# Which side of the SiLU that reorders tokens carries the stride: its write or its read

### What does this kernel compute?

```python
xr, gate = jnp.split(x @ W_in.T, 2, axis=-1)          # 2 x 1024 channels
xr = xr + t_emb[:, None, :]
xc = conv_general_dilated(xr.transpose(0, 2, 1), W_conv, (1,), [(3, 0)], feature_group_count=d_inner, ...) + b_conv
xc = silu(xc).transpose(0, 2, 1)
xn = layernorm(xc) * ln_g + ln_b
Bm, Cm, dt = split(xn @ W_xproj.T, 3)
dt = tanh(dt @ W_dt.T + b_dt) * 0.01
Ad = 1.0 + dt * -tanh(A_log)
Bd = Bm * minimum(norm(xn), 1.0)
def step(h, ...):                                     # 1024 steps, state (4, 16, 1024)
    h = clip(h * ad + bd * xt, -10.0, 10.0)
    yt = einsum('bd,bdh->bh', ct, h)
y = ys + D * xn
x = x + y * silu(gate) @ W_out.T
```

### What does the change do?

The SiLU visits the same elements in another order. Before, it walked its input from front to back and each result went 64 elements away from the one before it, or back. Now its output is walked from front to back, and the input is read at a step of two elements, first the even ones of 128 tokens and then the odd ones. Each result lands in the same place as before. It runs 64 times, twice for each chunk.

```diff
             def silu(c, quad, total):
 
                 act.wait_ge(conv_done[quad], c + 1)
-                act.activation(xc[:, 4 * quad:4 * quad + 4, :].rearrange("p a (r q) -> p a q r", r=2),
-                               total[:, :].rearrange("p (a q r) -> p a q r", a=4, r=2), ACT.Silu).then_inc(silu_done, 1)
+                act.activation(xc[:, 4 * quad:4 * quad + 4, :].rearrange("p a (r q) -> p a r q", r=2),
+                               total[:, :].rearrange("p (a q r) -> p a r q", a=4, r=2), ACT.Silu).then_inc(silu_done, 1)
```

### Where does the old version spend its time?

How to read it: one execution, slowest core, us unless ns; L and a number is a source line. 1 busy time by engine, 2 the same in 40 slices (tenths; PEclk the granted TensorE clock), 3 DMA queues, 4 the chain that set the end, 5 groups by cost and what they waited for, 6 DMA issues and landing times.

```text
span 1610.4 us, 32264 instructions
## 1 busy us (share of the span) xinstructions
PE 1478.4 (92%) x9824; PEld 900.2 (56%) x9824; DVE 1345.3 (84%) x2492; ACT 979.4 (61%) x2471; POOL 910.1 (57%) x793
## 2 busy tenths in 40 slices
PE   5478999989999999999999999998999899998884
PEld 4465656656555565655556565555666555654331
DVE  2228999979899898988989798988989799999993
ACT  3566766656667566656776566766667576674100
POOL 2345577646666665656667565664766566666111
PEclk8779999989999999999999999998999999999986
DMA  5212333332323333332333333233333323333300
GB/s 186 53 37 60 74 73 69 76 80 58 70 64 74 74 61 80 75 69 49 74 78 66 72 75 69 64 69 69 63 73 78 78 51 69 70 74 75 67 14 20
DMA packets 159975, 110.78 MB, mean 69 GB/s; under 512 B 74864, under 2 KB 142704, under 8 KB 159744
## 3 DMA queue, kind: packets, MB, share of 16 engines
q1 hardware_dynamic: 159872, 109.73, 30.3%
HBM read 32.10 MB, written 8.39 MB: 25 GB/s over the span
## 4 chain that ended last, share of the span: by engine, by line
DVE 54%; PE 26%; issue 13%; ACT 4%; DVEq 1%; POOL 1%; DMA 0%; SPq 0%; POOLq 0%; ACTq 0%
DVE w L889 28%; DVE g L894 23%; PE b_bank L338 8%; PE y_ps L378 4%; PE xb L363 3%; ACT taps L617 3%; PE o_ps L415 3%; PE o_ps L401 2%; PE a_bank L338 2%; PE a_bank L354 1%; PE o_ps L394 1%; DVE u L813 1%; DVEq L888 0%; DMA w_in_s<-w_in_d 0%; PE b_bank L426 0%
## 5 line engine op out<-in xcount | busy, mean ns | idle before, releaser
L889 DVE SCALAR_TENSOR_TENSOR w<-g,par,xb 128x512 f32<-128x512 f32 x1024 | 765.5, 748 | 135.9 <-PE xb L363 41.0
L894 DVE TENSOR_SCALAR g<-w 128x512 f32<-128x512 f32 x1024 | 524.1, 512 | 25.8
L338 PEld LDWEIGHTS b_bank<-x_t,w_in_s 128*128 128x128 f32 x2048 | 258.5, 198 | 91.5 <-issue 79.1
L617 ACT ACTIVATE taps<-b_bank,vec_s 128x128 f32<-128x128 f32 x1024 | 271.3, 414 | 51.4 <-PE b_bank L338 51.4
L338 PE MATMUL b_bank<-x_t,w_in_s 128*128 128x128 f32 x2048 | 284.8, 288 | 15.5 <-ACT taps L617 10.9
L378 PE MATMUL y_ps<-g,cw 128*32 128x512 f32 x2048 | 280.4, 620 | 6.3 <-DVE g L894 6.2
L401 PE MATMUL o_ps<-w_out_s,yg 128*128 128x512 f32 x512 | 278.4, 640 | 3.4 <-POOL yg L926 3.4
L363 PE MATMUL xb<-xs,uw 64*128 64x512 bf16 x1024 | 227.7, 441 | 56.0 <-DVE w L889 55.0
L221 POOL TENSOR_TENSOR cv<-taps 128x512 f32<-128x512 f32 x61 | 73.7, 1208 | 309.2 <-ACT xc L607 290.5
L363 PEld LDWEIGHTS xb<-xs,uw 64*128 64x128 bf16 x1024 | 73.2, 139 | 252.3 <-DVE w L889 160.3
L918 POOL TENSOR_TENSOR y_sum<-y_sum,d_xn 128x512 f32<-128x512 f32 x64 | 89.3, 1396 | 178.5 <-ACT y_sum L584 178.5
(11 more groups left out here) (105 smaller groups left out, 1670.5 us busy)
## 6 DMA issues: line engine op xcount, KB each, us to landing
xs<-parts SPq DMA_DIRECT2D x512, 128.0 KB
x_in<-x_d SPq DMA_DIRECT2D x32, 256.0 KB
x_gin<-x_d SPq DMA_DIRECT2D x32, 256.0 KB
uw<-u_turned SPq DMA_DIRECT2D x512, 4.0 KB
x_res<-x_d SPq DMA_DIRECT2D x32, 256.0 KB
out_d<-o_sb SPq DMA_DIRECT2D x32, 256.0 KB
w_in_s<-w_in_d SPq DMA_DIRECT2D x4, 512.0 KB, 7.5
w_in_s<-w_in_d SPq DMA_DIRECT2D x1, 2048.0 KB, 11.3
```

The lines of the kernel that those rows point to most:

```text
L338: mm = pe.matmul(bank[:, TOK * s:TOK * s + TOK], w_in_s[:, c, col0 + chan(jh):col0 + chan(jh) + P], src[:, c, :], start=(c == 0), stop=(c ...
L617: last = act.activation(taps[quad][:, d, tap, :, HIST:HIST + T], b_bank[:, TOK * d:TOK * d + TOK].rearrange("p (b t) -> p b t", b=B), ACT. ...
L889: dve.scalar_tensor_tensor(out=w[:, :], in0=g[:, (t - 1) % RING, :], scalar=par[kp][:, 0, t:t + 1], in1=xb[t % XB][:, :], op0=ALU.mult, op ...
L894: dve.tensor_scalar(g[:, t % RING, :], w[:, :], LIM, -LIM, ALU.min, ALU.max).then_inc(clipped, 1)
```

### How fast was the old version?

| | before |
|---|---|
| time, median of 3 | 1611.79 us |
| profiled execution, its own time | 1612.18 us |
| its span | 1610.4 us |
| TensorE (PE) busy | 1478.4 us, 92% |
| VectorE (DVE) busy | 1345.3 us, 84% |
| ScalarE (ACT) busy | 979.4 us, 61% |
| GpSimd (POOL) busy | 910.1 us, 57% |
| mean granted TensorE clock | 0.951 |

### Did it help?

Run time went up by 0.64%.

The changed kernel is slower: 1620.04 us (median of 13 runs, 1611.91 to 1630.51) against 1611.63 us (median of 13, 1604.66 to 1614.73), a ratio of 1.0064 with a 95% interval of 1.0041 to 1.0088 (the two medians alone give 1.0052). Three executions far above the others, 1672.0 and 3389.66 us of the kernel before and 1777.03 us of one experiment, count in no ratio. The profiled execution took 1617.71 us, 2.3 us less than the median, its span 1615.9 us.

The account below looks back on a forecast made before the run. The prediction took VectorE's scan and TensorE's ordered list together to bound the steady part. From 1611.8 us it took 2.5 for the filling and 1 for the indirect term, giving 1608.3 us, range 1601 to 1613.

Parts of the forecast that it names:

- The SiLU's own time: The changed ScalarE SiLU, run 64 times, falls from 1135 ns to about 0.60 us, the scattered write costing 0.54 us.
- ScalarE's slack in the scan: In the scan chunks ScalarE has slack, so none of the 35 us of ScalarE time saved shortens the kernel directly.
- The filling: Pipeline filling, 46.32 to 119.5 us: the chain of waits passes through five SiLUs, 5 x 0.5 = 2.5 us gained.
- The indirect term: GpSimd's later work in each chunk moves 0.5 us forward, changing its overlap with VectorE's clips: 1 us gain, several either way.
- the scan's 3 us of idle at the chunk's end: VectorE's scan idles 3 us where the second SiLU's transposes start, ended by TensorE's broadcast and not by the SiLU.
- The strongest way to the other side: GpSimd meets more clips, 0.15 us more in each of 28 chunks (4 us), and the strided read saves nothing: about 1615.

Follow-up runs that it names:

- run 64: Not a follow-up run: the text says only that the changed SiLU runs 64 times, twice for each chunk; no time or ratio belongs to this name.

### Why was the prediction wrong?

The main cause of the measured outcome: each SiLU became 0.44 us shorter, which moved GpSimd's additions, VectorE's steps and the copies of the broadcast inputs at a chunk's end against each other, just where VectorE jumps back to the start of the loop and waits for its instructions. This wait, which had alternated between a bad case (5.4 us, TensorE idle for 3.9 us, then half clock) and a good one (3.3 to 3.5 us, TensorE idle for 1.3 us, full clock), settled on a middle one at ten of eleven jumps (4.4 to 4.6 us, TensorE idle for 2.5 to 2.8 us), and TensorE's clock fell behind ten of the eleven. Ten turns of the loop rose from 930.5 to 941.4 us, 1.9 us of it in the waits and 9.0 in the rest of the turns; the first jump came 5.25 us sooner, by a gain in the filling of the pipeline, which made up for about half of it. Giving ScalarE the saved time back with a copy that nobody reads put the ten turns at 931.6 us and the kernel at 0.9985 of the time before; with the loop written out, so that no engine jumps, the same change saved 5.2 us (1557.47 to 1552.31 us).

The way from the SiLU to the jump stands in the traces, at 66 jumps of six kernels. GpSimd's first addition for the second half of the channels starts 0.08 us after the first half's SiLU ends. Where it starts ahead of VectorE's clip, the clip ends 0.28 us after the addition has ended (0.82 to 1.35 us long), and the jump mostly comes 6.5 us after the addition's start; where the clip starts first, it takes 0.43 us and the jump comes 5.2 us after. The copies start 6.3 us after that SiLU's start, however long it is (5.9 us where the copy that nobody reads stood ahead of it). So a SiLU that is 0.44 us shorter cuts their lead over the jump from 1.42 to 0.98 us (with 0.63 us of SiLU and no stride it was 0.91 to 0.93), and brings the addition ahead of the clip also in the turns in which it had come 0.14 to 0.16 us behind the clip's start, which were the good ones. The wait goes with the lead: 3.2 to 3.6 us at 0.1, 4.4 to 4.8 at 0.9 to 1.0, 5.4 to 5.6 at 1.4.

Point by point:

- **The SiLU's own time: right, size slightly off.** It was forecast to fall from 1135 to about 600 ns by putting the difference down to the scattered write; it fell to 692, and with neither side strided it took 632. So the write, each element 256 bytes from the last, cost 0.50 us per 128x512 tile, and the read at 8 bytes 0.06. The 598 ns that the forecast went by are of a SiLU that reads a PSUM bank; the in-order one on the SBUF tile took 0.03 us more. The Trainium skill, "SBUF — State Buffer", in the section "Door 1: The DMA port swizzle", says that SBUF has 16-byte cachelines and that a stride is free while two accesses fall into one line. These runs agree but for the 0.06 us, 9% of 632 ns.
- **ScalarE's slack in the scan: right as far as it goes.** The prediction gave the time saved on ScalarE no direct effect in the scan. Where the clock stayed full or fell for 3.4 us at most, a turn of the loop took 88.0 to 88.5 us between its waits, in both kernels. None of the saved 27 us of ScalarE time appeared there, and none was lost.
- **The filling: right in direction, undersized.** It was priced as five SiLUs on the chain of waits, 2.5 us. Without the loop's jumps the gain of the whole change was 5.2 us, and with the changed SiLU in the filling alone the kernel took 1607.41 us, 0.9984 of the time before. The five SiLUs bring about 2.2 us (five times 0.44), and the scan did start 2.3 us sooner (116.74 and 114.47 us); by the first jump the gain was 5.25 us. TensorE was at half clock for a different part of that stretch (0.57 from 124 to 131 us before, 1.00 after), which a sum of durations does not contain.
- **The indirect term: this is the step that failed.** The prediction saw that GpSimd's later work would move with the SiLU, and allowed 1 us of gain with several either way, by how long VectorE's clips take beside it. The clips' own time hardly changed (524.1 to 526.1 us in all). The shift did act, through one clip per chunk, and changing the first half's SiLU alone, for which GpSimd waits, was enough for a ratio of 1.0095; but its price came at the loop's jump, which the prediction had put at nothing, and was 10.9 us of loss over ten turns in place of 1 us of gain.
- **The rows that held the warning.** The prediction read the scan's 3 us of idle at the chunk's end as a wait for TensorE's broadcast, since the profile names that broadcast as what ended it. In the chain of waits the same time was 3.28 us of "issue" behind the jump at L200. TensorE's broadcast was done at 809.13 us, and VectorE came out of its jump at 809.39: the data came late too at this short wait, but the jump ended last. At the long wait before it the broadcast was done at 712.9 us and VectorE came out at 716.52. Six waits of up to 5.3 us named "issue" stood in the waits view of the kernel before, and two of the 40 slices showed the clock lower at such a wait (8 tenths in the slices from 322 and from 1087 us).
- **The strongest way to the other side** was given as about 1615 us (its own terms give 1615.8): more overlap of GpSimd with clips, and a strided read as dear as the write. The read was not, and the added overlap cost 2.0 us of clips in all. That way named the right neighbour and not the price: the direction came true by the jump, and the measured 1620.04 us lies outside the range of 1601 to 1613.

The Trainium skill, "Runtime: NRT & Kernel Launch", section "Instruction fetch mechanics", says that a taken branch whose target is no longer held on the engine forces a DMA fetch before execution can go on. VectorE's waits of 3.2 to 7.1 us at the jump, with two instruction packets in each of the 66, agree; it is the term that the prediction left out, and its size comes from the traces.

On the clock, the Trainium skill, "TensorE: Matmul & The Clock Gate", section "HAM oscillation — how this bites in real kernels", describes a loop in which a wait in every turn makes the clock fall anew each time. That is the pattern of the changed kernel. At the jumps of these traces no fall followed 1.3 us of TensorE idle time (15 cases) and one followed 3.9 us and more each time (22 cases); after 2.4 to 2.8 us the clock fell in nine of the ten cases of the changed kernel, in nine of ten where neither side was strided, and in six of nine where the first half alone was changed.

Some things stay open. Why GpSimd's addition meets the clip in every second turn of the kernel before, and why one turn in eleven of the changed kernel has a lead of 2.4 us, was not followed back. No run moved the copies alone, so their hold on the instruction packets is argued from the times. The loss is not proportional to the time at half clock: turns with 10.2 us of it took 89.5 to 89.6 us between their waits in the kernel before and 89.9 to 91.1 us in the changed one. And the traces are of single executions: they account for 5.5 us, where the medians differ by 8.4 us.

### What carries over to other kernels?

In a kernel that loops on the device, look for what each engine does at the jump back before pricing anything else. Here a wait named "issue" that recurred once per turn was part of the critical path, and its length went with what the DMA queues had begun in the microsecond before. A gain off the critical path was not harmless there: it moved a transfer against the jump and changed the idle time of TensorE, behind which its clock fell. To separate a change's own worth from such a pattern, measure it once with the loop written out, and once with its saved time given back by idle work.

### What did the runs show of the hardware?

- VectorE's jump back cost 3.2 to 7.1 us, with two 8 KB instruction packets in every wait, and VectorE went on 1.6 to 1.8 us after the second. ScalarE, GpSimd, TensorE and SyncE went through theirs in 0.2 to 0.3 us; why VectorE alone waits is not shown. The earlier the copies had started, the longer the wait: 3.2 to 3.6 us where they led the jump by 0.1 us, 5.4 to 5.6 us where they led by 1.4.
- A clip of VectorE (128x512, SBUF to SBUF) that started beside GpSimd's addition ended 0.28 us after the addition did, at 51 of 51 jumps; one that had started 0.08 us or more ahead of it took its usual 0.43 us, at 15 of 15.
- Writing out the loop took the kernel before from 1612.74 to 1557.47 us, with a granted clock of 1.00 over 1274 us.
- The spread of the times was wide with the changed loop and narrow without any: 1611.91 to 1630.51 us for the changed kernel, 1551.16 to 1552.81 us for the same kernel with the loop written out (four executions).
